# Rounded weights transposed as bf16, and separate slots for the quantised layer's products

## The chip, the cores and the metric

The kernel runs on one core of a Trainium2 chip. What counts is the device time of one launch in microseconds; of several runs the median is given. The engines are named as in the profile: PE (TensorE, matmuls and transposes; PEld are its weight loads), DVE (VectorE), ACT (ScalarE), POOL (GpSimd) and SP (SyncE, which only issues DMAs here).

## What is computed

x is 128 x 32 x 512 float32, that is 4096 rows of 512. Four layers follow each other, each adding to x what a conditioned feed-forward makes of it:

```python
x = x + ffn0(cond0(x))   # grouped conv of 9 taps + context; gelu MLP 512-2048-512
x = x + ffn1(cond1(x))   # cond1..3: per batch a 32x32 mix of channels from an attention over 8 kernels
                         # ffn1: octonion linear with ternary weights, silu(gate) * up, hidden 1360
x = x + ffn2(cond2(x))   # base linear + router of 15 logits, top 8, low-rank experts (lora)
x = x + ffn3(cond3(x))   # quantised: see below

def ternary_dequant(W):
    scale = mean(abs(W));  return scale * clip(round(W / scale), -1, 1)

# ffn3, per row of 512
qg, sg = quant(x * inv_gate);  qu, su = quant(x * inv_up)     # abs max / 127, round, clip
inter  = clip(silu(qg @ w_gate.T * sg * s_wgate) * (qu @ w_up.T * su * s_wup), -10, 10)
qi, si = quant(bf16(inter) * inv_inter)
out    = qi @ w_down.T * si * s_wdown
```

w_gate, w_up (256 x 512) and w_down (512 x 256) hold whole numbers from -127 to 127.

## The kernel before

The 4096 rows are 32 tiles of 128 rows, numbered 0 to 31; four tiles are a group. Layer 0 runs first, group by group (8 groups of 16 hidden chunks): in each of these 128 steps PE makes a hidden chunk and an output chunk, and small jobs of preparation stand in fixed steps between them (`PREP_AT`, lines 278 and 279). Among them are the ternary weights of layer 1. DVE rounds a weight to -1, 0 or 1 (`ternary`, line 1234), PE transposes it (`tern_turns`, `turns`) into the two-bank PSUM area `aux`, ACT copies it out (`turned`), DVE and ACT then place it.

Layers 1, 2 and 3 run together in slots. `UNITS` (line 291) are seven units of four tiles each (units 0 to 6, tiles 0 to 27) and two of two tiles (unit 7 with tiles 28 and 29, unit 8 with 30 and 31). A unit has 11 slots with a hidden chunk of layer 1 each (f 0 to 10) and one more per tile. Every other job of a tile stands at an offset from its unit's first slot, given by the tables at lines 293 to 309, and every engine walks the slots in order and does in each slot what its tables say, in a fixed order of kinds (`second`, and the loop at line 1893 for PE). So a table changes the order on all engines, and nothing else. Units 0 to 5 have TABLE0, unit 6 TABLE1, unit 7 TABLE2 and unit 8 TABLE3. The tables count from zero past the last hidden chunk of unit 8 too; there the slots hold no other work and only order the rest.

A name with a number, as `mix2:31`, is the job of that kind for that tile, and `small`, `route` and `lora_turn` are for a unit:
- `down1`: 22 matmuls of layer 1's down product, then x on DVE (line 1352); `split` and `mix2`: x_high on ACT, x_low on POOL, the channel mix of layer 2 on PE, cond on DVE, condT_high and condT_low.
- `small`: logits and low-rank products; `route`: five parts on DVE with an exp on ACT; `lora_turn`: PE transposes lora_in, and ACT and DVE make loraT; `base`: 12 matmuls; `lora`: 3 matmuls, then x on DVE (`sums2`, line 1359).
- `split3`: y_high on ACT, y_low on POOL; `cond3`: 3 matmuls, cond_bf on ACT; `smooth`: two products on POOL (line 1071); `scales`: abs_max and two more on DVE, and the rounding on ACT; `turn`: 8 transposes on PE, qT on DVE, and in the same slot gate_up, 8 matmuls, with two scalings on DVE; `silu`: ACT and POOL; `inter`: five operations on DVE, rounding on ACT; `last`: in one slot turn_inter (2 transposes), q_interT on DVE, down3 (2 matmuls), down_out on DVE, the add on POOL (line 1099) and the store by SP.

The weights of layers 2 and 3 come in at the end of layer 0 and are transposed in slots 1 to 11 of unit 0 (`LATE_AT`). The routines of `small`, `lora_turn` and turn_inter share one PSUM bank and wait for its last reader (`small_bank_read`, line 1792). Tile 31 has buffers and banks of its own (`lane_of`).

## Time and profile before

| | us |
|---|---|
| median of 3 runs | 1592.17 (1590.67 to 1592.9) |
| the profiled execution | 1595.96 |
| its span in the trace | 1594.0 |
| PE busy in it | 1519.2 (95%) |
| DVE, ACT, POOL busy | 659.4, 531.0, 725.9 |

Layer 0 takes the span up to about 795 us with its last outputs, layers 1 to 3 the rest; a unit of four tiles is 90.9 us long in the middle. The span counts from the first to the last record. Times in the rows are microseconds from the span's start. "Idle before" is the time for which an engine did nothing before an instruction, and the name behind the arrow is what ended it. PE's matmuls overlap, so the time between the starts of two rows is what a group holds of PE's stream, not the duration in the row.

### The profile page before, as it was taken

The page shows a single profiled execution, that of the slowest core. Times are in us where ns is not written, and L with a number is a line of the kernel's source. Part 1 is how long each engine was busy: PE and PEld are TensorE (multiplying, and loading weights), DVE is VectorE, ACT ScalarE, POOL GpSimd, SP SyncE. Part 2 cuts the span into 40 slices and gives each one's busy share as a digit, 9 for nine tenths or more (in the row PEclk, how much of TensorE's full clock was granted, in tenths as well). Part 3 has the DMA queues.
Part 4 walks back from the last instruction along what each step waited for, and adds up shares of the span by engine and source line. Part 5 has one row for each costly group of instructions (what it writes and reads, how often), then busy time and mean ns, then how long its engine had stood idle before and what let it go on. Part 6 is the DMA issues. An engine that isn't in the chain of part 4 may idle for free.

```text
span 1594.0 us, 25749 instructions
## 1 busy us (share of the span) xinstructions
PE 1519.2 (95%) x10506; PEld 808.2 (51%) x10506; DVE 659.4 (41%) x1370; ACT 531.0 (33%) x910; POOL 725.9 (46%) x659
## 2 busy tenths in 40 slices
PE   6999999999999999999999999999999999989884
PEld 5554444545455454554454555555545555565641
DVE  4532113142412342511132336565463746555655
ACT  2332111131311111111142436364453645353644
POOL 2333224342343333324343447566575756564553
PEclk9999999999999999999999999999999999999986
DMA  9603205032030312307040101010111110000000
GB/s 255 185 17 108 60 14 146 15 93 65 33 105 13 113 28 68 81 30 200 1 110 1 18 1 32 17 48 16 42 24 41 33 40 16 16 22 16 15 14 34
DMA packets 107612, 87.09 MB, mean 55 GB/s; under 512 B 51152, under 2 KB 83520, under 8 KB 107495
## 3 DMA queue, kind: packets, MB, share of 16 engines
q1 hardware_dynamic: 100295, 82.47, 18.3%
q10 hardware_dynamic: 7200, 2.97, 0.7%
q8 instruction: 84, 1.38, 0.4%
q14 instruction: 33, 0.27, 0.1%
HBM read 57.08 MB, written 26.94 MB: 53 GB/s over the span
## 4 chain that ended last, share of the span: by engine, by line
PE 83%; DVE 6%; ACT 5%; POOL 2%; issue 1%; DMA 1%; SPq 1%; ACTq 0%; POOLq 0%; DVEq 0%
PE hidden_bank L1774 14%; PE outs_bank L1785 10%; PE outs_bank L1580 9%; PE outs_bank L1581 9%; PE outs_bank L1582 9%; PE hidden_bank L1580 7%; PE hidden_bank L1581 7%; PE hidden_bank L1582 7%; PE aux_bank L1615 4%; PE outs_bank L1870 2%; PE aux_bank L1580 1%; PE aux_bank L1582 1%; PE aux_bank L1581 1%; DVE abs_max L1410 1%; PE aux_bank L1574 1%
## 5 line engine op out<-in xcount | busy, mean ns | idle before, releaser
L1120 POOL TENSOR_TENSOR hidden_low<-hidden,hidden_high 128x512 f16<-128x512 f32 x128 | 154.1, 1204 | 485.5 <-DVE hidden_high L1553 485.5
L996 ACT ACTIVATE hidden<-hidden_bank,b 128x512 f32<-128x512 f32 x128 | 88.0, 688 | 592.7 <-PE hidden_bank L1582 592.6
L1553 DVE CAST hidden_high<-hidden 128x512 f16<-128x512 f32 x128 | 57.3, 448 | 338.2 <-ACT hidden L996 338.1
L1580 PE MATMUL hidden_bank<-condT_high,w_high 128*128 128x512 f16 x512 | 196.6, 384 | 0.6 <-POOL condT_low L1047 0.6
L1581 PE MATMUL hidden_bank<-condT_low,w_high 128*128 128x512 f16 x512 | 196.4, 384 | 0.0
L1582 PE MATMUL hidden_bank<-condT_high,w_low 128*128 128x512 f16 x512 | 196.1, 383 | 0.0
L1580 PE MATMUL outs_bank<-w_high,hidden_high 128*128 128x512 f16 x512 | 194.3, 380 | 0.0
L1581 PE MATMUL outs_bank<-w_low,hidden_high 128*128 128x512 f16 x512 | 194.1, 379 | 0.0
L1582 PE MATMUL outs_bank<-w_high,hidden_low 128*128 128x512 f16 x512 | 194.0, 379 | 0.0
L1084 POOL TENSOR_TENSOR hidden_low<-hidden,hidden_high 128x512 f16<-128x512 f32 (+3 forms) x99 | 104.2, 1053 | 180.9 <-ACT hidden_high L930 180.8
L1774 PE MATMUL hidden_bank<-condT_high,oct_gate 128*128 128x512 f16 (+3 forms) x396 | 137.8, 357 | 8.1 <-ACT b_rows L917 7.1
L1774 PE MATMUL hidden_bank<-condT_low,oct_gate 128*128 128x512 f16 (+3 forms) x396 | 137.9, 357 | 0.0
L1785 PE MATMUL outs_bank<-oct_down,hidden_high 128*128 128x512 f16 (+1 forms) x352 | 134.6, 382 | 3.3 <-POOL hidden_low L1084 3.3
L1774 PE MATMUL hidden_bank<-condT_low,oct_up 128*128 128x512 f16 (+3 forms) x396 | 137.1, 355 | 0.0
L1774 PE MATMUL hidden_bank<-condT_high,oct_up 128*128 128x512 f16 (+3 forms) x396 | 137.1, 355 | 0.0
L1785 PE MATMUL outs_bank<-oct_down,hidden_low 128*128 128x512 f16 (+1 forms) x352 | 134.4, 382 | 0.0
L1481 DVE SCALAR_TENSOR_TENSOR hidden<-hidden_bank,oct_scales,b_rows 128x512 f32<-128x512 f32 (+3 forms) x99 | 68.4, 691 | 117.1 <-PE hidden_bank L1774 91.2
L1063 POOL TENSOR_TENSOR condT_low<-cond,condT_high 128x512 f16<-128x512 f32 x60 | 69.5, 1158 | 61.4 <-ACT condT_high L869 61.4
L1056 POOL TENSOR_TENSOR x_low<-x,x_high 128x512 f16<-128x512 f32 x60 | 69.6, 1159 | 52.7 <-ACT x_high L864 52.7
L930 ACT CAST hidden_high<-hidden 128x512 f16<-128x512 f32 (+3 forms) x99 | 56.1, 567 | 88.2 <-DVE hidden L1481 88.2
L1580 PEld LDWEIGHTS hidden_bank<-condT_high,w_high 128*128 128x128 f16 x512 | 50.8, 99 | 61.9 <-issue 6.8
L1582 PEld LDWEIGHTS hidden_bank<-condT_high,w_low 128*128 128x128 f16 x512 | 50.6, 99 | 62.0 <-issue 2.7
(293 smaller groups left out, 2742.3 us busy)
## 6 DMA issues: line engine op xcount, KB each, us to landing
x_between<-x SPq DMA_DIRECT2D x8, 1024.0 KB, 4.3
x<-x_between SPq DMA_DIRECT2D x8, 1024.0 KB, 5.2
out<-x SPq DMA_DIRECT2D x32, 256.0 KB, 2.0
x<-in_x SPq DMA_DIRECT2D x7, 1024.0 KB, 5.3
row_bias<-cond_bias SPq DMA_DIRECT2D x22, 256.0 KB, 3.9
stage<-in_L_ffn_inter_w SPq DMA_DIRECT2D x8, 512.0 KB, 6.5
stage<-in_L_ffn_output_w SPq DMA_DIRECT2D x8, 512.0 KB, 7.6
x_shifted<-x_padded_high SPq DMA_DIRECT2D x30, 130.0 KB, 2.6
```

The lines of the kernel that those rows point to most:

```text
L996: nc.scalar.activation(h32[:, f % 2, :], hid_bank[f % 2][:, :], ACT.Gelu_apprx_tanh, bias=h.b1[:, f:f + 1], scale=1.0 / WS).then_inc(s_act ...
L1056: nc.gpsimd.tensor_tensor(xs[1][:, m % GT, PAD:PAD + D], xb[BUFFER[g % GT]][:, t, :], xs[0][:, m % GT, PAD:PAD + D], ALU.subtract).then_in ...
L1063: nc.gpsimd.tensor_tensor(low, by_chunk(c32[:, m % 2, :]), high, ALU.subtract).then_inc(s_cl, 1)
L1084: nc.gpsimd.tensor_tensor(hid1[1][0:r, f, cols], h32[0:r, f % 2, cols], hid1[0][0:r, f, cols], ALU.subtract).then_inc(s_hl1, 1)
L1120: nc.gpsimd.tensor_tensor(hid[1][:, f % 3, :], h32[:, f % 2, :], hid[0][:, f % 3, :], ALU.subtract).then_inc(s_hl0, 1)
L1481: nc.vector.scalar_tensor_tensor(out=h32[0:r, f % 2, cols], in0=hid_bank[1][0:r, cols], scalar=h.tern[0:r, 1:2], in1=silu[0:r, cols], op0= ...
L1580: nc.tensor.matmul(out_ap, left[0], right[0], start=start and k == 0, stop=False)
L1581: nc.tensor.matmul(out_ap, left[0], right[1], start=False, stop=False)
L1582: ins = nc.tensor.matmul(out_ap, left[1], right[0], start=False, stop=stop and k == end)
L1615: ins = nc.tensor.matmul(area[:, at:at + 2 * C], rows[:, j, lo:lo + P], h.conv[:, g, :, :].rearrange("p w o -> p (w o)"), start=g == 0, st ...
L1774: ins = nc.tensor.matmul(bank[0:r, cols], w[:, kc, f * P:f * P + r], cT[s][:, UNITS[u][0] % 2, kc, cols], start=kc + s == 0, stop=kc + s = ...
L1785: ins = nc.tensor.matmul(out_bank[o % 2], hid1[s][0:r, f, t * P:(t + 1) * P], h.down[0:r, f, :], start=f + s == 0, stop=f + s == F1C)
```

## The change

Ternary weights are written as bf16 by DVE (`tern16_parts`) and transposed as bf16; gate/up and down weights of layer 3 are cast to bf16 by DVE in slot 0 of unit 0 into the buffer of layer 2's transposed rows, which is still free, and transposed as bf16. The transposes go to a bf16 view of the same PSUM area (`aux16`). ACT copies gate/up and down out in two pieces of 512 in place of one of 1024. `turn` and `last` are split into `turn`, `gate_up`, `turn_inter` and `down3`, each with a slot of its own. `small_bank_read` also waits for q_interT's reader, and down3 calls it.

```diff
+    h.tern16 = c0.take("tern_bf16", [P, 2048], BF16)
+    h.down16 = d0.take("tern_down_bf16", [OD, HK * OH], BF16)
...
-    "last": (32, 35, 38, 41)}
+    "turn_inter": (32, 35, 38, 41), "gate_up": (29, 32, 35, 38), "down3": (32, 35, 38, 41)}
...
-TABLE3 = {"down1": (11, 12), "mix2": (12, 13), "small": (14,), "route": 14, "base": (16, 17), "plus": (12, 14),
+TABLE3 = {"down1": (11, 12), "mix2": (12, 14), "small": (15,), "route": 15, "base": (17, 20), "plus": (19, 21),
...
+        def stage16(name):
+
+            if name == "dn":
+                return h.cT2[1][:, 0:2, :].bitcast(BF16).rearrange("p c (a d) -> p (c a) d", d=I3)
+            return h.cT2[0][:, :, :].bitcast(BF16)
+
+        aux16 = aux[:, :].bitcast(BF16)
...
-                    nc.scalar.copy(h.gu[:, lo:lo + 2, :], aux[:, :].rearrange("p (c d) -> p c d", d=D)).then_inc(s_free, 1)
+                    for c in range(2):
+                        ins = nc.scalar.copy(h.gu[:, lo + c, :], aux16[:, 1024 * c:1024 * c + D])
+                    ins.then_inc(s_free, 1)
...
-                ins = nc.vector.scalar_tensor_tensor(out=v, in0=v, scalar=h.half[0:n, 2 * m + 1:2 * m + 2],
+                ins = nc.vector.scalar_tensor_tensor(out=tern16_parts(m)[k], in0=v, scalar=h.half[0:n, 2 * m + 1:2 * m + 2],
...
+                    nc.vector.tensor_copy(stage16("gu"), h.stage_gu[:, :, :])
+                    nc.vector.tensor_copy(stage16("dn"), h.stage_dn[:, :, :]).then_inc(s_gu16, 1)
...
-                for _, w in due(slot, "turn"):
+                for _, w in due(slot, "gate_up"):
                     gate_up(w)
-                for _, w in due(slot, "last"):
+                for _, w in due(slot, "down3"):
                     down3(w)
...
-            def turns(name, jobs):
+            def turns(name, jobs, unit=ident):
                 for out_ap, in_ap in jobs:
-                    ins = nc.tensor.transpose(out_ap, in_ap, ident[0:in_ap.shape[0], 0:in_ap.shape[0]])
+                    ins = nc.tensor.transpose(out_ap, in_ap, unit[0:in_ap.shape[0], 0:in_ap.shape[0]])
...
+                        pe.wait_ge(s_gu16, 1)
+                        turns(name, square_turns(stage16("gu"), D, 2, int(name[2]), aux16, 1024), h.identb)
...
                 wait(pe, s_ll, emitted["lora_turn"])
+                wait(pe, s_qiT, emitted["turn_inter"])
                 wait(pe, s_dread, emitted["down3"])
...
             def down3(w):
                 n = lane_of(w)
                 pe.wait_ge(s_qiT, w + 1)
+                if n == 0:
+                    small_bank_read()
```

TABLE0 keeps its numbers, with gate_up in turn's slots and turn_inter and down3 in those of last. TABLE1 to TABLE3 have new numbers for nearly every kind.

First place, PE in the last unit around `lora_turn` (the row with lora_in). Before, from the last matmul of base:31, with turn:29, turn_inter:28, gate_up:29 and down3:28 (the rows with q_gate_up, q_inter, qT and q_interT), lora_turn and the first of lora:30:

```order
L1582 MATMUL outs_bank<-base_high,condT_low 128x512
L1856 MATMUL outs_bank<-identb,q_gate_up 128x128 x8
L1882 MATMUL aux_bank<-identb,q_inter 128x128 x2
L1870 MATMUL outs_bank<-gate_up,qT 128x256 x8
L1890 MATMUL aux_bank<-down,q_interT 128x512 x2
L1815 MATMUL aux_bank<-identf,lora_in 128x128 x2
L1580 MATMUL outs_bank<-lora_b_high,loraT_high 128x512
```

The same place in the changed kernel, up to the first matmul of cond3:30:

```order
L1606 MATMUL outs_bank<-base_high,condT_low 128x512
L1842 MATMUL aux_bank<-identf,lora_in 128x128 x2
L1604 MATMUL outs_bank<-lora_b_high,loraT_high 128x512
L1605 MATMUL outs_bank<-lora_b_low,loraT_high 128x512
L1606 MATMUL outs_bank<-lora_b_high,loraT_low 128x512
L1883 MATMUL outs_bank<-identb,q_gate_up 128x128 x8
L1897 MATMUL outs_bank<-gate_up,qT 128x256 x8
L1604 MATMUL outs_bank<-y_high,mix_high 128x512
```

lora_turn and lora:30 moved ahead of turn:29, gate_up:29, turn_inter:28 and down3:28.

Second place, DVE in the routing of the last unit, from the middle of the routing to lora_in. Before:

```order
L1392 SCALAR_TENSOR_TENSOR rest<-rest,logit_exp 128x30
L1410 TENSOR_REDUCE abs_max<-x_gate_up 128x2
L1413 TENSOR_SCALAR q_scale<-abs_max 128x2
L1415 RECIPROCAL q_reciprocal<-q_scale 128x2
L1395 TENSOR_TENSOR spread<-rest,expert_onehot 128x240
L1434 TENSOR_SCALAR inter_bf_171<-gate_out 128x256
L1436 TENSOR_TENSOR inter_smooth<-inter_bf_171,inv_inter_rows 128x256
L1438 TENSOR_REDUCE inter_abs_max<-inter_smooth 128x1
L1441 TENSOR_SCALAR inter_scale<-inter_abs_max 128x1
L1443 RECIPROCAL inter_reciprocal<-inter_scale 128x1
L1399 TENSOR_REDUCE expert_weight<-spread 128x16
```

And changed:

```order
L1434 TENSOR_REDUCE abs_max<-x_gate_up 128x2
L1437 TENSOR_SCALAR q_scale<-abs_max 128x2
L1439 RECIPROCAL q_reciprocal<-q_scale 128x2
L1413 TENSOR_REDUCE exp_sum<-logit_exp 128x2
L1414 TENSOR_TENSOR rest<-rest,logit 128x30
L1415 RECIPROCAL exp_sum<-exp_sum 128x2
L1416 SCALAR_TENSOR_TENSOR rest<-rest,logit_exp 128x30
L1419 TENSOR_TENSOR spread<-rest,expert_onehot 128x240
L1423 TENSOR_REDUCE expert_weight<-spread 128x16
L1424 TENSOR_TENSOR expert_weight<-expert_weight,exp_sum 128x16
L1426 TENSOR_TENSOR lora_in<-lora_h,expert_weight 128x256
```

The five operations of inter:28 left the routing, and scales:29 (abs_max to q_reciprocal) moved one part ahead.

Third place, PE at unit 6's `lora_turn` (lora_in, x4), in unit 7's slots. Before, from base:25's last matmuls over cond3:23 to the next gate chunk:

```order
L1580 MATMUL outs_bank<-base_high,condT_high 128x512
L1581 MATMUL outs_bank<-base_low,condT_high 128x512
L1582 MATMUL outs_bank<-base_high,condT_low 128x512
L1580 MATMUL outs_bank<-y_high,mix_high 128x512
L1581 MATMUL outs_bank<-y_low,mix_high 128x512
L1582 MATMUL outs_bank<-y_high,mix_low 128x512
L1815 MATMUL aux_bank<-identf,lora_in 128x128 x4
L1774 MATMUL hidden_bank<-condT_high,oct_gate 128x256
```

And changed, from the end of the up chunk before it:

```order
L1800 MATMUL hidden_bank<-condT_high,oct_up 128x256
L1800 MATMUL hidden_bank<-condT_low,oct_up 128x256
L1842 MATMUL aux_bank<-identf,lora_in 128x128 x4
L1800 MATMUL hidden_bank<-condT_high,oct_gate 128x256
L1800 MATMUL hidden_bank<-condT_low,oct_gate 128x256
```

base:25 moved behind lora_turn, and one hidden chunk (gate and up) stands between cond3:23 and lora_turn.

## Rows read from the trace of the kernel before

**Rows 1.** Stretches: from:to, length, busy us of PE, PEld, DVE, ACT, POOL, clock, DMA.
```profile
262.00:720.00 458.00, 455.83 (x3503) 234.55 (x3502) 150.51 (x358) 82.44 (x169) 160.56 (x135) 1.00 0.22 62
743.00:1386.00 643.00, 629.18 (x3853) 332.29 (x3852) 304.79 (x615) 286.86 (x477) 363.59 (x326) 1.00 0.12 32
1386.00:1524.00 138.00, 122.10 (x913) 80.63 (x912) 81.69 (x183) 68.62 (x129) 78.00 (x81) 0.99 0.06 17
1524.00:1594.00 70.00, 41.72 (x220) 22.11 (x218) 36.42 (x85) 25.53 (x42) 30.51 (x28) 0.74 0.06 23
1537.00:1546.00 9.00, 6.52 (x48) 5.50 (x49) 4.82 (x11) 3.96 (x7) 4.61 (x5) 0.50 0.00 0
```

**Rows 2.** Timeline of PE: start, duration, engine, line, names, forms, count.
```profile
290.35 2.69 PE L1622 MATMUL aux_bank<-identf,tern_in 128*128 128x128 f32 x12
292.97 0.39 PE L1580 MATMUL hidden_bank<-condT_high,w_high 128*128 128x512 f16 x1
...
528.19 1.16 PE L1622 MATMUL aux_bank<-identf,tern_down_in 64*128 64x64 f32 x16
529.28 0.39 PE L1580 MATMUL hidden_bank<-condT_high,w_high 128*128 128x512 f16 x1
...
823.89 1.04 PE L1622 MATMUL aux_bank<-identf,stage_down 128*128 128x128 f32 x8
824.76 0.38 PE L1774 MATMUL hidden_bank<-condT_high,oct_gate 128*128 128x512 f16 x1
```

**Rows 3.** Timeline of PE, eight bf16 transposes (turn) and what follows.
```profile
1403.50 0.62 PE L1856 MATMUL outs_bank<-identb,q_gate_up 128*128 128x128 bf16 x8
1403.96 0.38 PE L1785 MATMUL outs_bank<-oct_down,hidden_high 128*128 128x512 f16 x1
```

**Rows 4.** Groups by form: busy us, mean ns, idle before and releaser.
```profile
L1155 DVE CAST x_high<-x 128x2048 f16<-128x2048 f32 x7 | 8.6, 1222 | 6.7 <-DMA x<-x_between 6.7
```

**Rows 5.** Timeline of DVE, the hidden chunk behind the one-hot rows.
```profile
806.78 0.75 DVE L1481 SCALAR_TENSOR_TENSOR hidden<-hidden_bank,oct_scales,b_rows 128x512 f32<-128x512 f32 x1 [2.11 <-PE hidden_bank L1774]
```

**Rows 6.** Timeline of PE, its longer waits in units 7 and 8.
```profile
1428.70 0.27 PE L1774 MATMUL hidden_bank<-condT_high,oct_gate 128*128 128x256 f16 x1 [1.67 <-ACT b_rows L917]
...
1442.42 0.63 PE L1815 MATMUL aux_bank<-identf,lora_in 128*128 128x128 f32 x4 [1.17 <-DVE lora_in L1402]
...
1449.36 0.62 PE L1856 MATMUL outs_bank<-identb,q_gate_up 128*128 128x128 bf16 x8 [1.30 <-ACT q_gate_up L894]
...
1478.95 0.26 PE L1580 MATMUL aux_bank<-mix_high,x_high 128*128 128x128 f16 x1 [2.04 <-POOL x_low L1056]
...
1498.72 0.27 PE L1774 MATMUL hidden_bank<-condT_high,oct_gate 128*128 128x256 f16 x1 [1.42 <-ACT b_rows L917]
...
1501.89 0.61 PE L1890 MATMUL aux_bank<-down,q_interT 128*128 128x512 bf16 x2 [1.15 <-DVE q_interT L1448]
...
1519.74 0.62 PE L1856 MATMUL outs_bank<-identb,q_gate_up 128*128 128x128 bf16 x8 [1.80 <-ACT q_gate_up L894]
```

**Rows 7.** Timeline of the tail, PE, DVE and POOL.
```profile
1538.59 0.29 PE L1580 MATMUL aux_bank<-mix_high,x_high 128*128 128x128 f16 x1 [3.78 <-POOL x_low L1056]
...
1546.78 0.19 DVE L1365 SCALAR_TENSOR_TENSOR logit<-aux_bank,router_b_rows 128x30 f32<-128x30 f32 x1 [1.90 <-PE aux_bank L1582]
...
1556.65 0.42 DVE L1402 TENSOR_TENSOR lora_in<-lora_h,expert_weight 128x256 f32<-128x256 f32 x1
...
1561.88 0.41 PE L1815 MATMUL aux_bank<-identf,lora_in 128*128 128x128 f32 x2 [1.05 <-DVE down_out L1455]
...
1564.08 1.34 DVE L1359 SCALAR_TENSOR_TENSOR x<-outs_bank,x 128x512 f32<-128x512 f32 x2 [0.92 <-PE outs_bank L1582]
...
1565.50 2.44 POOL L1094 TENSOR_TENSOR y_low<-x,y_high 128x512 f16<-128x512 f32 x2 [0.26 <-ACT y_high L875]
...
1577.89 1.03 PE L1856 MATMUL hidden_bank<-identb,q_gate_up_last 128*128 128x128 bf16 x8 [1.18 <-ACT q_gate_up_last L894]
...
1590.24 1.26 POOL L1099 TENSOR_TENSOR x<-x,down_out_last 128x512 f32<-128x512 f32 x1 [0.81 <-DVE down_out_last L1455]
```

76 lines of the change are left out of this document (43 added, 33 removed).

## The prediction

> **What bounds the kernel now.** I read the busy times by stretch first [rows 1]. From 262 to 720 us (layer 0) TensorE (PE) is busy for 455.8 of 458 us, and from 743 to 1386 us for 629.2 of 643 us; no other engine reaches 60% there. In both stretches a microsecond taken off PE's own stream comes off the end. From 1386 us (the end of unit 6, then units 7 and 8 of two tiles each) it is 122.1 of 138 us, and from 1524 us 41.7 of 70 us: here PE waits for the serial chain of the last tiles, and the order in which every engine walks its queue decides. The change has one part for each regime: cheaper transposes in PE's stream, and a new order for units 6, 7 and 8. For units 0 to 5 the order is the same word for word: `turn_inter`, `gate_up` and `down3` stand where "last" and "turn" stood.
>
> **Transposes, PE.** 32 ternary, 16 down, 16 gate/up and 8 down-weight transposes go from float32 to bf16. Eight float32 ones of a 128x128 block hold the stream for 0.87 us (823.89 to 824.76) [rows 2]; eight bf16 ones of the same shape for 0.46 us (1403.50 to 1403.96) [rows 3]. So gate/up and down weights, three groups of eight, give 3 x 0.41 = 1.2 us. The ternary ones are dearer: twelve take 2.62 us (290.35 to 292.97) [rows 2], 0.218 each, twice the 0.109 of a 128x128 block, though half of them are only 42 wide. They alternate between 128 and 42 rows; the sixteen that don't alternate (eight of 128 columns, then eight of 42) cost 1.09 us, 0.068 each [rows 2]. No row shows an alternating bf16 pair. Upper bound of the saving: the alternation costs nothing in bf16, 32 x (0.218 - 0.0575) = 5.1 us. Lower bound: the extra over a plain pair (0.436 - 0.218 = 0.218 us) stays for all 16 pairs, 5.1 - 16 x 0.218 = 1.6 us. The half-way value, 3.3 us, is nearest to what I read in the rows: load and matmul of such a pair don't overlap, and each becomes shorter. The sixteen down ones give about 0.2 us (0 to 0.4). Sum 4.7 us, bounds 2.8 to 6.7.
>
> The rows show the cost of alternating, 0.436 us for a pair [rows 2]. The Trainium skill, TensorEngine Tiling (Array Packing), Key Properties, says that a change of tiling mode (not just of tile) drains TensorE; if the 42-row form counts as another mode, the drain stays with bf16, and this part would give 3.0 us in all in place of 4.7. No run here shows which.
>
> **What pays for them.** DVE casts the two weight stages to bf16 at slot 128 (PE's first slot of layer 1): 2048 and 1024 elements. A cast of 2048 elements takes 1.22 us [rows 4], so the two cost about 1.85 us. They stand behind the one-hot rows, after which DVE sits idle for 2.11 us until 806.78 [rows 5]: hidden with about 0.2 us to spare, and without that cover 1.85 us of delay to one hidden chunk, on whose bank PE waits a chunk later. ACT reads 2 x 512 in place of 1 x 1024 elements out of PSUM for each of three groups, some 0.2 us more each, beside PE work. PE's new wait for the cast comes three chunks (about 13 us) after it. The ternary rounding writes bf16 in place with the same instruction count: nothing. Against the 4.7 us I put 0.
>
> **Units 6 and 7, to 1524 us.** PE idles here for the reasons in [rows 6]; I took each of the long idle stretches and asked what now stands in front of it.
> - 1428.70, 1.67 us: ScalarE's two table loads for exp and SiLU delay b_rows. The exp moves one slot later, where `base:24` (12 matmuls at 0.216, 2.6 us) stands behind it: gain about 1.3.
> - 1442.42, 1.17 us: `lora_turn` of unit 6 waits for lora_in. `base:25` no longer stands in front of it and one hidden chunk (1.75 us) does, while DVE makes lora_in after that chunk: loss about 2.2. The same `base:25` then covers the 1.30 us at 1449.36: gain 1.3.
> - 1478.95, 2.04 us, `mix2:29` waits for x_low: `cond3:25` (0.65) moves in front: gain 0.7.
> - 1519.74, 1.80 us, `turn:27`: `base:29` moves in front of it, from the slot before `turn:26`: gain 1.8. The wait of `turn:26` grows by those 2.6 us, but takes up the hole of 1.42 at 1498.72 (the two table loads again, one slot apart): loss 1.2.
> - 1501.89, 1.15 us, `down3:24` waits for the transposed tile made in its own slot; it now has the next slot: gain 1.15.
> Gains 6.25, losses 3.4: I take 3 us of gain. The bounds are all gains and no loss, 6, and the losses twice as dear with half the gains, since a long wait also lowers the clock: 3 us slower.
>
> **The tail, from 1524 us.** Times of before are in [rows 7]. DVE walks in order, and this sets the end. The chain of tile 31, the last, is: small products end 1546.6; logit 1546.78; routing ends with lora_in at 1557.07; `lora_turn` on PE at 1561.88, because down_out of tile 28 stood in front of it; x of tiles 30 and 31 from 1564.08 to 1565.42; their y_low until 1567.94; `turn:31` at 1577.89; the last add ends at 1591.50.
>
> The new order, walked with durations of this stretch. Inter scaling and SiLU of tile 27 go to slots in which DVE and ACT idled behind PE's down products; `mix2:31` stays at 1538.6, since it still waits for GpSimd's x_low of tile 31, and logits stay at 1546.8. Cond3 and smooth of tile 29 come before the routing, so in the routing DVE has scales:29 (about 2 us) but no down3:27 and no inter:28: lora_in ends at about 1553.1 instead of 1557.07, 4.0 us sooner. `lora_turn` is next on PE (behind it `turn:29`), not behind down3:28: 1553.1 instead of 1561.88. Of these 8.8 us much is given back. Inter:28 now stands between lora_turn and x of tile 30 on DVE (1.6 us), giving 1556.8; and `lora:31` waits on PE behind turn:29, gate_up:29, cond3:30 and down3:28, so x of tile 31 ends at about 1563.2, only 2.2 before the 1565.42 of before. y_low of tile 31 ends about 1565.0 (before 1567.94), smooth:31 1569.3, and with scales:30 out of the way by then the rounding on ACT ends at 1573.3 (`turn:31`, which waits for it, started at 1577.89). From `turn:31` on both orders are the same and take 13.6 us to the end of the last add. Gain 4.5 us. Bounds: 2, if x of tile 31 is all that counts; 7.5, if the new PE work between 1534.8 and 1538.6 keeps the clock up, which was 0.50 from 1537 to 1546, 1.2 of 2.4 GHz, with 6.5 us of PE work in it [rows 1], of which up to 3.2 come back.
>
> SP's stores follow `down3`; nothing but later stores stands behind them in units 7 and 8, so they cost nothing until the last, which is unchanged.
>
> **The sum.** 4.7 + 3 + 4.5 = 12.2 us. The profiled execution took 1595.96 us, of which its span is 1594.0; the sum gives 1583.8 for such an execution. The median of the three runs shown is 1592.17, 3.8 lower, and the same sum gives 1592.17 - 12.2 = 1580.0.
>
> **Rivals.**
> 1. The tables bring nothing in sum: what the tail gains, units 6 and 7 lose, because base:25 and base:29 leave the places where they covered waits. Then only the transposes count: 1592.17 - 4.7 = 1587.5. For it: the two growing waits are as sure as the gains. Against: lora_turn's 8.8 us. Chance 0.16.
> 2. The clock stays up in the tail, because PE gets cond3:29, turn_inter:27 and down3:27 into the 3.78 us hole before mix2:31 [rows 7]: 4.7 + 4.5 + 7.5 = 16.7, with 1.5 more in the body than I took, 1575.5. For it: the clock fell to 0.50 only after that hole. Against: down3:27 waits for scales:28 on DVE, so a hole of about 2.3 us stays. Chance 0.2.
> 3. Slower: `turn:26` and lora_turn of unit 6 wait so long that the clock falls at each, as after 1537, where 9 us of clock 0.50 held 6.5 us of PE work, half of it (3.3) extra. Each place then costs its wait and 3.3 more: 5.5 and 5.9, and like holes at slots 122 to 124, where exp and SiLU tables load with only hidden chunks behind, another 5.9. With no gain in the body and a tail held to 2: 1592.17 - 4.7 - 2 + 17.3 = 1602.8; it turns slower once these holes cost over 6.7 us. Chance 0.05.
> 4. The change does not do what it says for the transposes: the pair in bf16 costs what it did (its time is all drain), and the gain there is 1.4: 1583.3. Chance 0.09, inside the range.
> The forecast itself has 0.5.
>
> **Range and chances.** The forecast's own bounds, not all at once, are 1576 to 1585; rivals 1, 2 and 4 lie at 1587.5, 1575.5 and 1583.3. Range 1574 to 1588.5, which leaves out rival 3 and the far edges, about 0.15. A difference of 0.2%, 3.2 us, is about what a measurement tells from none. Faster than 1589.0: forecast, 2, 4 and most of rival 1, 0.89; within 0.2%: a weaker rival 1, 0.06; slower 0.05.
>
> **What would show it.** Ternary groups of twelve hold PE's stream for some 1.6 us instead of 2.62 (0.7 if the upper bound holds); groups of eight gate/up transposes for 0.46. `lora_turn` of the last unit some 6.3 us after the logits, where it was 15.1. From logit to the last add's end 40 us where it was 44.7. PE idle in units 6 and 7 below 12 us instead of 15.9. The prediction is wrong if lora_turn of unit 6 or turn:26 waits over 4 us, or if x of tile 31 is not earlier relative to the last down product.

## The result, and the profile after

| | us |
|---|---|
| before, median of 20 runs | 1592.82 (1590.66 to 1596.35) |
| changed, median of 20 runs | 1587.74 (1584.8 to 1592.95) |
| ratio | 0.997 (0.9961 to 0.9978) |
| the profiled execution of the changed kernel, and its span | 1584.99, 1583.0 |

The change is faster by 5.1 us (3.5 to 6.2), where 12.2 were forecast. The median lies inside the forecast range of 1574 to 1588.5, but the gain is less than half of the one forecast. The two profiled executions differ by 11.0 us, twice the medians' difference, so the trace alone would have looked like a confirmation. The windows of the changed kernel beside [rows 1]; the first three stretches are those of [rows 1], and the two short ones lie behind waits in unit 7 and in the last unit. Columns as there:

```profile
262.00:720.00 458.00, 455.91 (x3523) 233.16 (x3522) 150.93 (x359) 82.50 (x171) 161.64 (x136) 1.00 0.22 62
743.00:1386.00 643.00, 627.55 (x3852) 330.99 (x3851) 307.68 (x619) 286.47 (x480) 365.40 (x327) 1.00 0.11 30
1386.00:1524.00 138.00, 123.05 (x918) 82.61 (x917) 80.33 (x185) 70.69 (x133) 81.46 (x83) 0.98 0.06 19
1524.00:1583.00 59.00, 31.71 (x181) 17.58 (x179) 34.35 (x77) 23.01 (x37) 26.41 (x25) 0.71 0.06 23
1411.50:1415.50 4.00, 4.00 (x32) 3.62 (x33) 2.62 (x6) 2.87 (x6) 2.92 (x3) 0.57 0.09 10
1530.00:1536.00 6.00, 4.49 (x36) 3.45 (x36) 2.71 (x5) 2.21 (x3) 4.70 (x5) 0.61 0.12 44
```

From 1386 to 1524 us PE idles for 15.0 us of 138, hardly less than the 15.9 of before and not under 12 as forecast. (The changed kernel is further on in the program at the same time; in the same stretch of the program, 1377.9 to 1515.9 us, it idles for 15.0 us too.) The transposes, PE's timeline, to be held against [rows 2]:

```profile
289.10 1.77 PE L1646 MATMUL aux_bank<-identb,tern_bf 128*128 128x128 bf16 x12
290.80 0.39 PE L1604 MATMUL hidden_bank<-condT_high,w_high 128*128 128x512 f16 x1
...
524.56 0.74 PE L1646 MATMUL aux_bank<-identb,tern_down_bf 64*128 64x64 bf16 x16
525.24 0.39 PE L1604 MATMUL hidden_bank<-condT_high,w_high 128*128 128x512 f16 x1
...
817.44 0.61 PE L1646 MATMUL aux_bank<-identb,condT_low 128*128 128x128 bf16 x8
817.89 0.38 PE L1800 MATMUL hidden_bank<-condT_high,oct_gate 128*128 128x512 f16 x1
...
820.27 0.22 PE L1604 MATMUL aux_bank<-mix_block_high,x_high 128*128 128x128 f16 x1 [0.49 <-ACT down L866]
```

Twelve ternary ones hold PE for 1.70 us (before 2.62), four for 0.56 (0.83); two sets of each give 2.4 us. The sixteen of the down weights take 0.68 (1.09), eight gate/up or down ones 0.45 (0.87). Together 4.1 us. The last line is a wait that before does not have: PE needs the bank that ACT now empties in two copies, and 0.49 us go back. So 3.6 us stay. The casts on DVE are hidden as forecast; the hidden chunk behind them still finds DVE idle for 0.39 us:

```profile
798.99 1.21 DVE L1356 CAST condT_high<-stage_gate_up 128x2048 bf16<-128x2048 f32 x1
800.12 0.68 DVE L1357 CAST condT_low<-stage_down 128x1024 bf16<-128x1024 f32 x1
801.19 0.75 DVE L1505 SCALAR_TENSOR_TENSOR hidden<-hidden_bank,oct_scales,b_rows 128x512 f32<-128x512 f32 x1 [0.39 <-PE hidden_bank L1800]
```

**Where the 11.0 us between the two traces are.** I took the start of every hidden chunk in both (hidden_low on POOL in layer 0, b_rows on ACT in layer 1). The changed kernel is 1.3 us ahead at the very first chunk, gains 2.8 at the ternary and down transposes, 1.55 between chunks 96 and 104 of layer 0 (around 650 us), 0.8 in unit 0, then 1.7 at once at the end of unit 0, nothing at all from there to unit 6, and 2.9 from unit 6 to the end. Only 3.6 and 2.9 of that belong to the change. The 1.55 and the 1.7 stand where both kernels wait nearly equally long (2.17 and 2.09 us for x_shifted near 648 us, 2.72 us in both in unit 0). Both timelines of PE at the first down product of unit 0, and the clock behind it; before, then the changed kernel:

```profile
849.76 0.39 PE L1785 MATMUL outs_bank<-oct_down,hidden_high 128*128 128x512 f16 x1 [2.72 <-POOL hidden_low L1084]
```
```profile
845.00:850.00 5.00, 2.28 (x16) 1.10 (x14) 1.44 (x2) 1.60 (x3) 3.16 (x4) 1.00 0.00 0
850.00:855.00 5.00, 5.00 (x17) 1.98 (x16) 0.00 (x0) 0.00 (x0) 0.82 (x1) 0.66 0.00 0
```

```profile
843.38 0.39 PE L1811 MATMUL outs_bank<-oct_down,hidden_high 128*128 128x512 f16 x1 [2.72 <-POOL hidden_low L1106]
```
```profile
838.50:843.50 5.00, 2.28 (x17) 1.20 (x15) 1.44 (x2) 1.71 (x3) 3.15 (x4) 1.00 0.00 0
843.50:848.50 5.00, 5.00 (x26) 2.47 (x25) 0.16 (x1) 0.00 (x0) 0.93 (x1) 1.00 0.00 0
```

The wait is 2.72 us in both. In the one the clock then fell to its lower level (17 matmuls in 5 us), in the other it did not (26 matmuls). At these two places the edit has no part in it. A kernel's own runs spread over 6 to 8 us, and the spread goes with the clock: over the twenty runs of the changed kernel the mean granted clock is 0.983 in the five fastest and 0.977 or 0.978 in the five slowest.

**Units 6 and 7**, PE's longer waits in the changed kernel, for [rows 6]:

```profile
1411.49 0.22 PE L1604 MATMUL aux_bank<-base_high,condT_high 128*128 128x143 f16 x1 [1.95 <-POOL condT_low L1085]
...
1425.84 0.27 PE L1800 MATMUL hidden_bank<-condT_high,oct_gate 128*128 128x256 f16 x1 [0.69 <-ACT b_rows L939]
...
1428.30 0.62 PE L1883 MATMUL outs_bank<-identb,q_gate_up 128*128 128x128 bf16 x8 [1.43 <-ACT q_gate_up L916]
...
1437.48 0.63 PE L1842 MATMUL aux_bank<-identf,lora_in 128*128 128x128 f32 x4 [3.47 <-DVE lora_in L1426]
...
1473.00 0.23 PE L1604 MATMUL aux_bank<-mix_high,x_high 128*128 128x128 f16 x1 [1.39 <-POOL x_low L1078]
...
1495.26 0.27 PE L1800 MATMUL hidden_bank<-condT_high,oct_gate 128*128 128x256 f16 x1 [2.24 <-ACT b_rows L939]
...
1497.48 1.03 PE L1883 MATMUL outs_bank<-identb,q_gate_up 128*128 128x128 bf16 x8 [1.19 <-ACT q_gate_up L916]
...
1505.84 0.41 PE L1842 MATMUL aux_bank<-identf,lora_in 128*128 128x128 f32 x2 [2.19 <-DVE lora_in L1426]
```

The forecast waits are there (lora_turn of unit 6 at 3.47, where 1.17 + 2.2 was said; mix2:29 at 1.39, 2.04 less 0.65). Three are not in the working: the small products of unit 6 wait 1.95 for condT_low, turn:22 (1428.30) waits 1.43 for its rounding on ACT where it waited 0.48 before, and lora_turn of unit 7 waits 2.19 for lora_in.

**The tail**, DVE, PE, ACT and POOL in order of time, for [rows 7]:

```profile
1538.30 0.19 DVE L1389 SCALAR_TENSOR_TENSOR logit<-aux_bank,router_b_rows 128x30 f32<-128x30 f32 x1 [2.00 <-PE aux_bank L1606]
```
```profile
1544.62 0.41 PE L1842 MATMUL aux_bank<-identf,lora_in 128*128 128x128 f32 x2 [1.14 <-DVE lora_in L1426]
```
```profile
1553.99 0.68 DVE L1383 SCALAR_TENSOR_TENSOR x<-outs_bank,x 128x512 f32<-128x512 f32 x1
1555.63 1.23 DVE L1458 TENSOR_SCALAR inter_bf<-gate_out 128x256 bf16<-128x256 f32 x1 [0.96 <-POOL gate_out L1102]
1556.89 1.37 DVE L1460 TENSOR_TENSOR inter_smooth<-inter_bf,inv_inter_rows 128x256 f32<-128x256 bf16 x1
...
1559.02 1.20 DVE L1434 TENSOR_REDUCE abs_max<-x_gate_up 128x2 f32<-128x1024 f32 x1
1560.25 1.07 DVE L1437 TENSOR_SCALAR q_scale<-abs_max 128x2 f32<-128x2 f32 x1
...
1561.44 1.20 DVE L1434 TENSOR_REDUCE abs_max_last<-x_gate_up_last 128x2 f32<-128x1024 f32 x1
```
```profile
1562.93 1.06 ACT L916 ACTIVATE q_gate_up<-x_gate_up 128x1024 bf16<-128x1024 f32 x1
1563.89 1.32 ACT L913 ACTIVATE x_gate_up_last<-x_gate_up_last,q_reciprocal_last 128x512 f32<-128x512 f32 x2
```
```profile
1566.35 1.03 PE L1883 MATMUL hidden_bank<-identb,q_gate_up_last 128*128 128x128 bf16 x8 [0.42 <-ACT q_gate_up_last L916]
```
```profile
1579.25 1.26 POOL L1121 TENSOR_TENSOR x<-x,down_out_last 128x512 f32<-128x512 f32 x1 [0.82 <-DVE down_out_last L1479]
```

From the logits to the end of the last add 42.2 us, where it was 44.7 and 40 were forecast. Up to y_low of tile 31 the forecast order of events holds to some 0.3 us; the loss is behind it. The rows of 1555.63 to 1561.44 put the rounding of tile 30 on ACT so late that tile 31's, whose scales end at 1563.05, starts only at 1563.89.

### The profile page after: what moved, and what is told of

The parts are those of the page before. It is cut to its first block, busy times and chain, and to the rows that moved or that the text cites. A ratio compares the mean times of both kernels' runs of the same rounds, so it can differ in the third digit from the quotient of the medians.

```text
span 1583.0 us, 25827 instructions
## 1 busy us (share of the span) xinstructions
PE 1508.6 (95%) x10506; PEld 803.0 (51%) x10506; DVE 660.6 (42%) x1372; ACT 531.3 (34%) x913; POOL 727.6 (46%) x659
## 4 chain that ended last, share of the span: by engine, by line
PE 85%; DVE 5%; ACT 4%; POOL 1%; issue 1%; DMA 1%; SPq 1%; ACTq 0%; POOLq 0%; DVEq 0%
PE hidden_bank L1800 15%; PE outs_bank L1811 10%; PE outs_bank L1604 9%; PE outs_bank L1606 9%; PE outs_bank L1605 9%; PE hidden_bank L1604 7%; PE hidden_bank L1605 7%; PE hidden_bank L1606 7%; PE aux_bank L1639 4%; PE outs_bank L1897 2%; PE aux_bank L1604 2%; PE aux_bank L1606 1%; PE aux_bank L1605 1%; PE aux_bank L1598 1%; PE outs_bank L1883 1%
## 5 line engine op out<-in xcount | busy, mean ns | idle before, releaser
L1078 POOL TENSOR_TENSOR x_low<-x,x_high 128x512 f16<-128x512 f32 x60 | 69.5, 1159 | 49.7 <-ACT x_high L886 49.7
L939 ACT ACTIVATE b_rows<-hidden_bank,oct_scales 128x512 f32<-128x512 f32 (+3 forms) x99 | 63.1, 638 | 56.9 <-PE hidden_bank L1800 56.7
```

Of the source, the lines that this page charges most:

```text
L1078: nc.gpsimd.tensor_tensor(xs[1][:, m % GT, PAD:PAD + D], xb[BUFFER[g % GT]][:, t, :], xs[0][:, m % GT, PAD:PAD + D], ALU.subtract).then_in ...
```

## The experiments

Sixteen runs, one of them the changed kernel once more. Ratios are to the kernel before, on the same chip, each from 5 to 12 executions. Where the intervals of two kernels overlap, the table alone doesn't tell them apart.

| run | median us | ratio (95% interval) |
|---|---|---|
| bf16 transposes alone | 1590.29 | 0.9986 (0.9977 to 0.9996) |
| new tables alone | 1591.62 | 0.9998 (0.9986 to 1.001) |
| old TABLE1 and TABLE2 | 1600.1 | 1.0047 (1.0034 to 1.006) |
| inter:29 later | 1584.66 | 0.9956 (0.994 to 0.9971) |
| base:25 back | 1589.45 | 0.9973 (0.9962 to 0.9985) |
| unread matmuls, body | 1585.95 | 0.9956 (0.9943 to 0.997) |
| unread matmuls, tail | 1589.62 | 0.998 (0.9971 to 0.9989) |
| both, and inter:29 later | 1585.1 | 0.9949 (0.9935 to 0.9964) |
| small back | 1586.82 | 0.9962 (0.9947 to 0.9976) |
| the changed kernel again | 1588.92 | 0.9972 (0.9958 to 0.9985) |
| combined | 1585.16 | 0.9946 (0.9931 to 0.9961) |
| old TABLE1 | 1587.04 | 0.9966 (0.9955 to 0.9976) |
| old TABLE2 | 1601.76 | 1.0059 (1.0043 to 1.0074) |
| old tables, transposes regrouped | 1588.21 | 0.9971 (0.9961 to 0.998) |
| combined, regrouped | 1582.82 | 0.9933 (0.9917 to 0.9948) |

The sixteenth, the changed kernel with the ternary transposes regrouped, was run for its trace. From the traces, the time in us between the starts of the first chunks of units 6, 7 and 8, to the last chunk, and from there to the end of the span:

| trace | unit 6 | unit 7 | unit 8 | rest | sum |
|---|---|---|---|---|---|
| before | 89.6 | 65.0 | 44.5 | 72.5 | 271.6 |
| transposes alone | 89.6 | 65.0 | 43.2 | 74.1 | 271.8 |
| changed | 92.0 | 65.3 | 41.4 | 70.0 | 268.7 |
| changed, again | 92.0 | 65.3 | 41.3 | 70.0 | 268.6 |
| tables alone | 92.0 | 68.1 | 41.7 | 67.8 | 269.6 |
| base:25 back | 92.0 | 68.3 | 41.5 | 70.1 | 271.8 |
| small back | 90.5 | 66.8 | 41.4 | 70.0 | 268.7 |
| old TABLE1 | 89.6 | 65.0 | 43.4 | 70.8 | 268.8 |
| old TABLE2 | 92.0 | 64.7 | 41.9 | 83.0 | 281.6 |
| inter:29 later | 92.0 | 68.1 | 41.5 | 68.8 | 270.4 |
| unread matmuls, body | 92.0 | 65.3 | 41.5 | 70.6 | 269.3 |
| unread matmuls, tail | 92.2 | 67.5 | 41.6 | 69.3 | 270.6 |
| combined | 90.5 | 69.5 | 41.7 | 65.3 | 267.1 |
| combined, regrouped | 92.0 | 65.3 | 41.7 | 67.7 | 266.7 |
| old tables, regrouped | 89.6 | 65.0 | 43.2 | 74.8 | 272.6 |

The row of before needs care. Its 44.5 us for unit 8 hold a fall of the clock (0.51 from 1479 to 1482 us, behind the wait for x_low of [rows 6]); four other traces with unit 6's old table have 43.2 to 43.4. And its last stretch is short: the same order of the tail takes 74.1 and 74.8 us in the two other traces with all of the old tables, at a mean granted clock of 0.72 and 0.68 where before has 0.75. So against before the new tables seem to bring 0.4 us up to the last chunk and 2.5 behind it. Against the transposes alone, which differ from the changed kernel by the tables only, they cost 1.0 us up to the last chunk (197.8 becomes 198.7) and bring 4.1 behind it. The sums, 2.9 and 3.1 us, agree; how they divide hangs on the clock of single traces.

**Each half alone.** First all of the transposes' part with the three tables of before ("last" as turn_inter and down3, "turn" as gate_up), of which two lines stand here:

```diff
-TABLE2 = {"down1": (11, 12), "mix2": (12, 13), "small": (15,), "route": 17, "base": (16, 22), "plus": (12, 12),
+TABLE2 = {"down1": (11, 12), "mix2": (12, 13), "small": (15,), "route": 15, "base": (16, 19), "plus": (12, 13),
...
```

> The bf16 transposes with the tables of before. Theory A (the two traces): every transpose group is shorter by what the two traces show, 0.92 and 0.27 us for each ternary set of twelve and four, 0.41 for the down set, 0.42 to 0.43 for each of three groups of eight, 4.1 us in all, and nothing of it is given back, since PE is the bound there: ratio to before about 0.9974 (4.1 us less). Theory B: part of it is given back further on (the wait for the casts, ACT's split copies), so less than 2.5 us is left. Rival C: the transposes hold nearly all of the 5 us and the tables nothing, which this run and the next tell together.

2.2 us (0.6 to 3.7). Its trace shows the same steps as the changed kernel's at every group, 2.8 us by chunk 88 of layer 0 and 0.8 in unit 0. The 3.6 us net of its trace lie inside the interval, at its edge; theory A's 4.1 don't, and theory B's limit of 2.5 does. In this trace the 1.6 us more in the last stretch take back part of the gain. A second look at this is below, with a larger gain in the same place. Then the tables, with every weight transposed in float32 as before:

```diff
-                turns(f"T{m}", jobs, h.identb)
+                turns(f"T{m}", jobs)
...
```

> The new tables with the float32 transposes of before. Theory A: they bring what is left of the 5.1 us, 1 us (0 to 3): ratio about 0.9993. The one trace of after gives 2.9 us from unit 6 to the end. The prediction's own terms for this part were 7.5 us. In the trace: lora_turn of the last unit 6.3 us after the logits and the last add's end about 42 us after them, as in the trace of after.

0.3 us (from 2.2 faster to 1.6 slower): by themselves the tables bring nearly nothing in the median. The two halves come to 2.5 of the 5.1 us. Put on top of the transposes the tables are worth some 2.5 us (0.9986 becomes 0.997). The intervals are wide enough for either, so what the tables are worth in the median isn't settled. The trace has lora_turn 6.3 us behind the logits as expected, and a fall of the clock behind the wait of lora_turn of unit 6, five microseconds at half the clock, that the changed kernel's own trace escaped (1.00 from 1439 to 1444 us); unit 7 then takes 68.1 us and not 65.3:

```profile
1447.18 1.09 PE L1818 MATMUL aux_bank<-identf,lora_in 128*128 128x128 f32 x4 [3.47 <-DVE lora_in L1404]
```
```profile
1447.00:1452.00 5.00, 4.82 (x22) 3.53 (x23) 2.97 (x8) 1.88 (x4) 3.59 (x4) 0.50 0.07 8
```

In the tail it is the other way round. Both kernels wait 2.52 us for q_interT there; the changed kernel's clock fell behind the wait (0.61 from 1530 to 1536 us, in the windows above), and with the tables alone it did not. The changed kernel's wait, then that of the tables alone with its clock:

```profile
1529.60 0.59 PE L1920 MATMUL aux_bank<-down,q_interT 128*128 128x512 bf16 x2 [2.52 <-DVE q_interT L1472]
```
```profile
1542.83 0.59 PE L1896 MATMUL aux_bank<-down,q_interT 128*128 128x512 bf16 x2 [2.52 <-DVE q_interT L1450]
```
```profile
1543.20:1549.20 6.00, 4.49 (x57) 3.69 (x56) 3.27 (x7) 2.31 (x4) 4.75 (x5) 1.00 0.12 44
```

The last logits come 23.1 us behind the last chunk with the clock up and 25.3 with it down, which is about the difference between the two in the last column but one of the table.

**Which table.** Both old tables of units 6 and 7 in the changed kernel, then each alone:

```diff
-TABLE1 = {"mix1": (4, 5, 6, 11), "down1": (11, 12, 13, 14), "mix2": (12, 13, 14, 15), "small": (14, 16), "route": 17,
+TABLE1 = {"mix1": (5, 6, 7, 10), "down1": (11, 12, 13, 14), "mix2": (12, 13, 14, 15), "small": (15, 16), "route": 16,
...
-TABLE2 = {"down1": (11, 12), "mix2": (12, 13), "small": (15,), "route": 17, "base": (16, 22), "plus": (12, 12),
+TABLE2 = {"down1": (11, 12), "mix2": (12, 13), "small": (15,), "route": 15, "base": (16, 19), "plus": (12, 13),
...
```

> The changed kernel with the old tables for units 6 and 7 (TABLE1 and TABLE2), so that only the last unit's order and the transposes are new. If the new order of units 6 and 7 is worth the 3 us of the prediction, this is 3 us slower than the changed kernel (ratio to before 0.9988); if, as the two traces read, it is worth about 1 us or less because lora_turn of unit 6, lora_turn of unit 7 and turn:26 now wait, it is the same as the changed kernel (0.9970) or up to 2 us faster (0.9957).

> The changed kernel with unit 6's old table alone. Chunks of units 6 and 7 take 154.6 us in both traces with the old tables and 157.3 (clock kept behind lora_turn) to 160.3 us with the new. If unit 6's table is what costs this (lora_turn of unit 6 without base:25 in front, small products moved), these two units come back to about 155 us and the median falls 2 to 4 us under the changed kernel's, ratio to before about 0.995. If the gain of units 8 and the end needs it (as with both old tables, which was 0.8% slower than the changed kernel), the last unit is later by as much.

> The changed kernel with unit 7's old table alone. In the run with units 6 and 7 old the tail grew from 70 to 83 us: unit 7's late jobs then stood in front of the last unit's on DVE and PE. Expected: if that was unit 7's table, this is as slow (ratio 1.004 to 1.008); if it was unit 6's, as fast as the changed kernel.

The first was 7.5 us slower than before, outside everything expected. The two others tell why. With unit 7's old table, alone or with unit 6's, the tail grows to 83 us: in the trace with it alone PE waits 4.33 us for condT_low of tile 31 and later 5.82 for its y_low, because POOL and DVE walk through tile 28's and 29's jobs first. The last unit's new order needs unit 7's. Unit 6's table is another matter. With the old one its chunks and unit 7's are back to 154.6 us from 157.3, as expected, and the median isn't better (0.9966 for 0.997): unit 8 takes 43.4 in place of 41.4 and the rest 70.8 in place of 70.0. It moves work about and is worth nothing here, either way.

**The covers in unit 6.** base:25 back in front of lora_turn, and small back in its slot:

```diff
-    "base": (19, 22, 24, 25), "plus": (12, 15, 20, 21), "lora_turn": 22,
+    "base": (19, 21, 24, 25), "plus": (12, 15, 20, 21), "lora_turn": 22,
```

> The changed kernel with base:25 moved back in front of unit 6's lora_turn (one slot earlier). Theory F: the wait of lora_turn of unit 6, 3.47 us in every trace with the new tables and 1.2 us in every trace with the old, is where units 6 and 7 give their gain back; in two of three traces the granted clock fell to 0.5 behind it and unit 7 took 68.1 us in place of 65.3. With base:25 in front the wait is 0.9 us, the clock doesn't fall there, and turn:25 waits some 1.3 to 2.6 us more: 1 to 3 us faster than the changed kernel (ratio to before 0.996 or less). Rival G (the prediction's step): the move only shifts the wait from one place to the other and the clock has no part in it: within 0.5 us of the changed kernel (0.997).

0.9973, nothing gained. Rival G held for the time. The wait of lora_turn shrinks to 0.89 us as said, and turn:23, which base:25 had covered in the changed kernel (no wait there), now waits 2.25. (The expectation calls it turn:25. The 1.43 us of the changed kernel are turn:22's, and they stay 1.43 here.) Behind the 2.25 the granted clock was 0.63 from 1448.34 to 1453 us, so this trace doesn't show that the clock has no part in it:

```profile
1442.19 0.63 PE L1842 MATMUL aux_bank<-identf,lora_in 128*128 128x128 f32 x4 [0.89 <-DVE lora_in L1426]
...
1448.34 0.62 PE L1883 MATMUL outs_bank<-identb,q_gate_up 128*128 128x128 bf16 x8 [2.25 <-ACT q_gate_up L916]
```

```diff
-TABLE1 = {... "small": (14, 16), "route": 17,
+TABLE1 = {... "small": (15, 16), "route": 17,
```

> The changed kernel with the first small products of unit 6 back in their old slot (TABLE1, small from 14 to 15). Theory K: their move is a term that the prediction left out. With them gone, PE waits 1.95 us for condT_low of tile 27 in place of 0.67, and in five of seven traces with the new tables the granted clock fell to half behind that wait, which costs 1.6 us more; with the old tables it never did there. With them back the wait is about 0.7 us and the clock stays: 1 to 2.5 us faster than the changed kernel in the same call. Rival: the work only moves from one wait to another and the clock then falls at the next wait (lora_turn of unit 6, 3.47 us): within 0.5 us.

0.9962 against 0.9972 for the changed kernel on the same chip, with intervals that overlap almost whole: not told apart. The wait for condT_low is gone and the clock stayed up, but turn_inter waits 1.82 us for q_inter a few microseconds later, and units 6 and 7 take 157.3 us together, as in the changed kernel. The rival again, apart from the clock. Together these two say, by one trace each: in a stretch where PE's slack is spread over many waits, filling one opens the next.

**Unread matmuls in long waits.** Is the clock the cause of the steps, or an effect? These kernels shorten no wait; they only give PE something to do in it:

```diff
+            def fill(bank, n):
+                for _ in range(n):
+                    nc.tensor.matmul(bank[:, 0:P], h.identb[:, :], h.identb[:, :], start=True, stop=True)
...
                 emitted["lora_turn"] += 1
+                fill(small_bank, LORA_FILL.get(u, 0))
                 pe.wait_ge(s_lin, u + 1)
...
                 pe.wait_ge(s_oread, max(o - 1, GT * L0G))
+                if w == 0:
+                    fill(out_bank[o % 2], DOWN_FILL)
+                pe.wait_ge(s_hl1, F1C * (u + 1))
```

> The changed kernel with matmuls added whose output nobody reads: 40 of 128x128 bf16 in front of the wait of unit 6's lora_turn (2.3 us of the 3.47), and 32 in front of the first down product of unit 0 (1.8 us of a 2.7 us wait near 845 us, behind which the clock fell to half in three of six traces, 1.65 us each). No wait is shortened. Theory F (the clock falls behind long waits, by chance): 1 to 2.5 us faster in the median and a narrower spread; no stretch of low clock between 262 us and unit 8. Rival G: no change, within 0.5 us, as PE waits for the same things.

2.2 us under the changed kernel by the ratios, with intervals that overlap a little, and five runs within 4.2 us. The time between chunk 9 of unit 0 and chunk 1 of unit 1 has two values in the traces, 38.6 us and 40.0 to 40.3. Of fourteen traces without the fill six have the long one; of four with it none. That is likely the fill's work but not shown: at eight short ones in fourteen, four in a row would come by chance about once in nine times. Nor is the narrow spread, as the run with small back, which has no fill, kept six runs within 3.7 us. And this trace has a stretch of low clock that theory F ruled out, 0.51 from 1413 to 1416 us, behind the wait for condT_low that was not filled. The wait itself, with the fill in front:

```profile
843.73 0.39 PE L1815 MATMUL outs_bank<-oct_down,hidden_high 128*128 128x512 f16 x1 [0.93 <-POOL hidden_low L1108]
```
```profile
838.50:843.50 5.00, 4.29 (x53) 3.31 (x51) 1.44 (x2) 1.92 (x3) 3.15 (x3) 1.00 0.00 0
```

In the tail the same was tried before cond3:31, turn_inter:29, turn:30 and turn_inter:30 (with the bank's waits moved ahead of the data's):

```diff
+                fill(turn_banks[n], TAIL_FILL.get(("turn", w), 0))
                 pe.wait_ge(s_qr, w + 1)
```

> The changed kernel with such unread matmuls in four waits of the last unit: 20 before cond3:31, 14 before turn_inter:29, 28 before turn:30, 34 before turn_inter:30, each filling 40 to 60% of the wait at full clock. In the trace of after the clock is 0.5 for most of the time behind the last base product, and turn:30 to the last down3 hold some 6.5 us of PE work, half of it due to the clock. Theory F: the clock stays up, the chain loses 2 to 3 us. Rival H: filling half of each wait is not enough to keep the clock, and where it is low a fill takes twice as long, 2.3 to 3.9 us, nearly the wait: no gain or up to 1 us slower.

0.998, no gain. Neither theory is quite right: the rest is 69.3 us, 0.7 less than in the changed kernel, with a mean granted clock of 0.85 in it for 0.75, far from the 2 to 3 us. And units 1 to 5 take some 0.75 us longer, 0.16 each from unit 2 on (91.06 for 90.90), which takes that back; the moved waits are the only edit that reaches them.

> Both fills, and inter:29 behind scales:30. The sum by theory F: 1 to 2.5 (body), 2 to 3 (tail) and 1 to 1.5 (inter:29) faster than the changed kernel, 1581 to 1583.5 us. By the rivals G and H only inter:29 counts: 1584.7 as in its own run.

0.9949, 1 us more than inter:29 alone by the ratios but not told apart from it, as the rivals G and H had it, and less than the sum. With inter:29 later turn:30 hardly waits, and its fill stood in its way for 1.6 us; the combined kernels below leave it out.

**inter:29 on DVE.** One number:

```diff
-    "scales": (26, 30), "turn": (28, 36), "silu": (30, 41), "inter": (34, 46), "turn_inter": (39, 58),
+    "scales": (26, 30), "turn": (28, 36), "silu": (30, 41), "inter": (34, 52), "turn_inter": (39, 58),
```

> The changed kernel with one number changed: inter:29 on DVE and ACT moves behind scales:30. Theory D: the prediction's tail term failed at this place. inter:29 waits for POOL's product of gate_out until 1555.63 us and then holds DVE until 1559.0, and scales:30 stands behind it though its input is there at 1554.9; the roundings of tiles 30 and 31 on ACT then stand one behind the other, and turn:31 starts 1.4 us late. With inter:29 behind scales:30, scales:30 starts at about 1555.0, its rounding is out of the way at 1560, scales:31 is as before, and turn:31 starts about 1.0 us sooner: 1.0 to 1.5 us faster than the changed kernel. Rival E: inter:29 now collides with scales:31 on DVE instead (it would end at about 1561), so that the gain is under 0.5 us.

DVE's timeline and the last add:

```profile
1561.38 1.22 DVE L1434 TENSOR_REDUCE abs_max<-x_gate_up 128x2 f32<-128x1024 f32 x1 [0.24 <-POOL x_gate_up L1093]
...
1563.29 1.23 DVE L1458 TENSOR_SCALAR inter_bf<-gate_out 128x256 bf16<-128x256 f32 x1
...
1567.78 1.22 DVE L1434 TENSOR_REDUCE abs_max_last<-x_gate_up_last 128x2 f32<-128x1024 f32 x1 [1.96 <-POOL x_gate_up_last L1093]
```
```profile
1584.43 1.26 POOL L1121 TENSOR_TENSOR x<-x,down_out_last 128x512 f32<-128x512 f32 x1 [0.81 <-DVE down_out_last L1479]
```

Its logits are at 1544.73. scales:30 starts 16.7 us behind them in place of 20.7, inter:29 is done some 2 us before scales:31's input is there, turn:31 starts 27.2 us behind the logits in place of 28.1, and from the logits to the end it is 41.0 us in place of 42.2. That step is firm: the changed kernel's second trace and those of the tables alone, base:25 back, small back and the regrouped transposes all have 42.2. Theory D held, rival E didn't. In the medians it is 2.2 us under the changed kernel by the ratios, with overlapping intervals.

**Regrouped ternary transposes.**

```diff
-                turns(f"T{m}", jobs, h.identb)
+                turns(f"T{m}", jobs[0::2] + jobs[1::2], h.identb)
```

> The changed kernel with the ternary transposes in another order: first those with 128 rows, then those with 42. In the trace of after twelve that alternate hold PE for 1.70 us (0.142 each) where eight plain ones take 0.45 (0.057 each). If the extra is the alternation, twelve take 0.7 to 0.8 us here and four 0.25 to 0.35; if the 42-row transposes are dear by themselves, 1.7 and 0.56 as before.

```profile
289.35 0.75 PE L1646 MATMUL aux_bank<-identb,tern_bf 128*128 128x128 bf16 x12
290.03 0.39 PE L1604 MATMUL hidden_bank<-condT_high,w_high 128*128 128x512 f16 x1
```

0.68 us for twelve, where alternating took 1.70. The extra was the alternation, and 2.45 us more came off PE's stream than bf16 alone gives. And with the old tables:

> Old tables, bf16 transposes, ternary ones with 128 and 42 rows apart. From the traces of the single parts: 3.6 us (bf16, of 4.1 in the groups 0.5 is given back in a new wait for ACT's copy of the down weights) and 2.45 us (twelve 0.68 in place of 1.70, four 0.35 in place of 0.56) are 6.0 us: ratio 0.9962. If gains in PE's stream of layer 0 didn't reach the end, as the 2.2 us of the run with the transposes alone could be read, it would be about 0.998.

4.6 us (3.2 to 6.2), and 2.4 more than without the regrouping, measured on another chip, which is what the groups say. Both runs of this pair lie some 1.4 us under their groups' sums, inside their intervals. So time from layer 0 does reach the end; whether a microsecond of it is lost stays open. Their last stretches, 74.1 and 74.8 us for before's 72.5, are longer by about that much.

**Together.** Small back, inter:29 later, fills in the body and at cond3:31, turn_inter:29, turn:31 and turn_inter:30, waits moved only there; then the same with regrouping and without small:

> The changed kernel itself once more, as the base for the others of this call: ratio to before 0.997, a spread of some 8 us between its own runs. Theory F says that its trace has the same waits as the first one to 0.1 us, and that where the time differs, it differs in steps of 1 to 3 us behind waits of 2 us and more, with the clock at 0.5 there.

> All that theory F and K ask for: small back in its slot, inter:29 behind scales:30, unread matmuls before lora_turn of unit 6 and the first down product of unit 0, and in the last unit before cond3:31 (22), turn_inter:29 (30), turn:31 (8) and turn_inter:30 (28), with the order of the semaphore waits left as it was in all other tiles (in the run with tail fills that order had cost 0.7 us over units 2 to 7). 1580 to 1584 us if they add up, 0.3 to 0.5% under the changed kernel; 1585, as the run with both fills, if small adds nothing.

> The changed kernel with regrouped ternary transposes, inter:29 behind scales:30, unread matmuls in the body, and before cond3:31, turn_inter:29, turn:31 and turn_inter:30. 2.45 us less than the combined kernel of the last call by the regrouping: ratio to before 0.993, 1582 us.

The changed kernel repeated itself (0.9972), its units 6 to 8 and the rest to 0.1 us; but 1.5 of the 1.8 us between its two traces are there at the very first chunk and not in steps behind waits. The combined one gives 0.9946, 1585.2 us, which is what was said for the case that small adds nothing. In its trace the clock stayed up in the tail (logits at 23.2 us, rest 65.3), but fell behind turn:22 (0.57 from 1429 to 1433 us), and unit 7 takes 69.5. With the regrouping it is 0.9933, 10.7 us (8.3 to 13.2) under before, the lowest ratio here; its interval still overlaps that of the combined one.

## Why the prediction was wrong

**Transposes: mechanism right, size too large.** 4.7 was said, 4.1 are in the groups and 3.6 stay. The term that was mis-sized is the ternary one, 3.3 for 2.4. I had put the alternating pair half-way; it costs 0.283 us in bf16 (1.70 / 6) and 0.113 regrouped (0.68 / 6), so an extra of 0.17 stays of the 0.218 in float32. That saves 2.4 us, half-way between my lower bound of 1.6 and the 3.3 that I took. The down part gave 0.4 for 0.2. The rule that I set beside it (the Trainium skill, TensorEngine Tiling (Array Packing), Key Properties: a change of tiling mode drains the engine) agrees with these rows in so far as the extra goes with the alternation; that the 42-row form is another mode isn't shown. Its 3.0 us for the part were 1.1 too few for the groups' 4.1, my 4.7 were 0.6 too many. ACT's split copies, put at nothing "beside PE work", opened the new wait of 0.49. The casts cost nothing, as said.

**Units 6 and 7: the term of 3 us failed.** The single waits came out as worked (3.47, 1.39, down3:24 gone, b_rows at 0.69). What failed is the list: I only asked what covers the waits that existed. Two moves that opened new ones aren't in it, `small` of unit 6 from 15 to 14 (wait from 0.67 to 1.95) and `route` of unit 7 from 15 to 17 (lora_turn of unit 7 then waits 2.19); turn:22 waits 1.43 where it waited 0.48, which takes back the gain on b_rows; and b_rows at slot 123 went from 1.42 to 2.24. To the last chunk the gain is 0.4 us against before's trace (199.1 to 198.7), which holds a fall of the clock in unit 8, and a loss of 1.0 against the transposes alone. Five traces with the new tables have more clock falls in unit 7 (65.3 becomes 67.5 to 69.5) and take 201.3 to 201.8 us to the last chunk. The runs with base:25 and small back show that these covers can't be had twice.

**The tail: mechanism right, one step failed, 2.5 of 4.5.** lora_in 4.1 us sooner (4.0 said), lora_turn 8.8 sooner (8.8), x of tile 31 and y_low within 0.3 us of the places worked out. The step that failed is "with scales:30 out of the way by then". inter:29 stands ahead of it on DVE, waits for POOL's product and then takes 3.4 us, not the 1.6 that its durations elsewhere gave, while POOL is busy beside it. turn:31 came 1.5 us late, 0.5 of it there already when smooth:31 ends, and the end stretch was 14.2 and not 13.6. The experiment with one number gives 1.25 of the 2.0 back, 0.9 of it at turn:31. The 2.5 are against before's trace; against the transposes alone it is 4.1, with the clock of that trace in it, so that the sum's 4.5 can't be called far off or near by one trace.

**The rivals.** Rival 1 named the time (1587.5 for a median of 1587.74), at a chance of 0.16, and half of the reason: units 6 and 7 lose what they gain. That it hit so closely is in part luck, as the transposes alone gave 2.2 us and not its 4.7. Its other half, that the tail's gain is lost there too, is not what the traces show, they have 2.9 us for the tables; but in the medians the tables alone are 0.3. Rival 2's clock stays up in the tail in two traces, the tables alone and the combined kernel, and not in the changed kernel's; it is worth 2.1 us when it comes. Rival 3's falls came too, but at 1.4 to 3 us each they don't make it slower. Rival 4 is out, as twelve take 1.70 us and not 2.62. I had taken the gains of units 6 and 7 for as sure as the tail's. In short 12.2 = 4.7 + 3 + 4.5 became 6.5 = 3.6 + 0.4 + 2.5 in traces, and 5.1 in medians, in which new long waits may also cost clock now and then.
